# Moving a DRAM clear, two weight loads and the last block's normalisation into the prologue of a fused attention and expert kernel

## The edit

- The clear of `z_dram` is issued by the sync engine after three weight loads of the prologue, no longer in unit 0; its source is the first thing GpSimd makes. Six of the eight weight tables are loaded in the prologue (four before); the loads in unit 2 fall away.
- The values' constant fill moves from GpSimd to VectorE, the copy of the first transposed block from ScalarE to VectorE. The fourth block's moments and normalisation come forward, and its transposes leave step 0 for a place ahead of the steps. ScalarE clears both pairs of query buffers at its start.
- Routing goes from steps 7 to 14 to steps 5 to 11, the sends begin at step 12 (15 before), 6 per unit (7 before).
- The first lead of the maxima is 15 items (16 before), and in the last batch it falls from 24 to 20 items; `MAX_STEPS` becomes 58 (56 before), and what is counted from it moves too. Two output tasks move a step; the maxima of unit 1 are turned without their special place.

```diff
-    MAX_STEPS = (UNITS * ITEMS - AHEAD) // PER_STEP
+    LAST_BATCH = STEPS - G * QT
+    LAST_LEAD = 20
+    MAX_STEPS = (UNITS * ITEMS - LAST_LEAD + PER_STEP - 1) // PER_STEP
-    ROUTE_AT = (7, 8, 9, 11, 12, 13, 14)
-    PREFIX_AT = 10
-    SEND_AT = 15
-    VALUES_AT = (7, 26, 38)
+    ROUTE_AT = 5
+    PREFIX_AT = ROUTE_AT + 2
+    SEND_AT = ROUTE_AT + 7
+    VALUES_AT = (6, 26, 38)
-    SENDS = (2, 2, 2, 1)
-    SENT_AT = SEND_AT + 8
-    EARLY_WEIGHTS = 4
+    SENDS = (2, 1, 1, 2)
+    SENT_AT = SEND_AT + 10
+    EARLY_WEIGHTS = 6
+    CLEAR_BEHIND = 3
-    FIRST = ITEMS + 4
-    SECOND_ROW_AT = 2
+    FIRST = ITEMS + 3
 def first_item(t):
-    return FIRST + PER_STEP * t + min(t, 4) + min(max(0, (t - FFN_AT // 2) // 2), AHEAD - FIRST - 4)
+    return FIRST + PER_STEP * t + min(t, 5) + min(max(0, (t - FFN_AT // 2) // 2), AHEAD - FIRST - 5) \
+        - min(max(0, (t - LAST_BATCH) // 2), AHEAD - LAST_LEAD)
-        if kt == (2 if b == 1 else 1) and g == 1 and 1 <= b < B:
+        if kt == (1 if b == 2 else 2) and g == 1 and 1 <= b < B:
             tasks.append((t, "on_turn", b - 1))
-        if kt == 1 and g == 2 and 1 <= b < B:
+        if kt == (2 if b == B - 1 else 1) and g == 2 and 1 <= b < B:
             tasks.append((t, "wo", b - 1))
 # sync engine
             for w in range(EARLY_WEIGHTS):
+                if w == CLEAR_BEHIND:
+                    sp.wait_ge(pre_made, 2)
+                    sp.dma_start(z_dram.rearrange("(j p) r -> p j r", p=P), zs).then_inc(z_cleared, 16)
                 load_weights(w)
-                if u == 0:
-                    sp.wait_ge(pre_made, 2)
-                    sp.dma_start(z_dram.rearrange("(j p) r -> p j r", p=P), zs).then_inc(z_cleared, 16)
                 if u == 2:
-                    for w in range(EARLY_WEIGHTS, E - 2):
-                        load_weights(w)
                     sp.dma_start(wall[:, :, O_B2:WW], b2.partition_broadcast(P)).then_inc(w_in, 16)
 # TensorE, ahead of the steps
             task("max_t", 0)
+            turn_x(3)
 # VectorE
+            nc.vector.memset(vp[:], 2.0).then_inc(vp_set, 1)
+            dve.wait_ge(vp_set, 1)
+            nc.vector.memset(vp[:, 0:2 * QT * H // 2 * VB].rearrange("p (n t w) -> p n t w", t=3, w=VW)[:, :, 1, :], 0.0
+                             ).then_inc(vp_set, 1)
+            dve.wait_ge(xnT_full, 1)
+            nc.vector.tensor_copy(xnT[:, 0:S], bank(0)).then_inc(xnT_done, 1)
             first_moments(2)
+            first_moments(3)
 # ScalarE
-            clear_q(1, 0, 1)
-            turned_x(0)
+            clear_q(1)
+            clear_q(2)
 # GpSimd: zs made first; the order of the roots and norms
+            first_rstd(0)
+            pool.wait_ge(rstd_done, 1)
+            nc.gpsimd.memset(raw(kst[96:97, 0, :, :]), 1.0).then_inc(kst_ones, 1)
+            pool.wait_ge(kst_ones, 1)
+            first_rstd(1)
+            first_rstd(2)
+            norm(1)
+            first_rstd(3)
+            norm(2)
+            norm(3)
```

More of the change, by code:

```diff
@@ L125, in build @@
             continue
-        for at, kind in ((0, "x_turn"), (1, "affinity"), (6, "aff_turn")):
-            if t == at:
-                tasks.append((t, kind, 0))
+        if t in (0, 1):
+            tasks.append((t, ("affinity", "aff_turn")[t], 0))
         if t == PREFIX_AT:
@@ L253, in build @@
         vp_set = sem("vp_set")
-        qst_zero = [sem(f"qst_zero{pair}") for pair in (1, 2)]
+        qst_zero = sem("qst_zero")
         kst_ones = sem("kst_ones")
@@ L423, in place_q @@
                 if pair < QRING // 2:
-                    sp.wait_ge(qst_zero[pair - 1], (1, 4)[pair - 1])
+                    sp.wait_ge(qst_zero, pair)
                 else:
@@ L486, in turn_x @@
             def turn_x(b):
-                dst = bank((0, 1, PV, MISC)[b])
+                dst = bank((0, 1, PV, PV)[b])
                 if b >= 1:
@@ L491, in turn_x @@
                     pe.wait_ge(kd_done, 2)
+                if b == 3:
+                    pe.wait_ge(xnT_done, 3)
                 for c in range(QT):
@@ L495, in turn_x @@
                     mm = nc.tensor.transpose(dst[:, P * c:P * (c + 1)], xn[:, QT * b + c, :], ident[:])
-                mm.then_inc(misc_full if b == B - 1 else xnT_full, 1)
+                mm.then_inc(xnT_full, 1)
             def project(dst, w, b):
@@ L573, in weighted @@
                     pe.wait_ge(v_done, 1)
-                    pe.wait_ge(xnT_done, B - 1)
+                    pe.wait_ge(xnT_done, B)
                 elif kt == 0 and g == 0:
@@ L590, in task @@
                 dst = bank(MISC)
-                if kind == "x_turn":
-                    turn_x(B - 1)
-                    return
                 if kind == "max_t":
@@ L744, in _ @@
                 for j in range(4):
-                    if j == (1 if t == SECOND_ROW_AT else 3):
+                    if j == 3:
                         for kind, arg in tasks_at(t):
@@ L749, in _ @@
                         score(t, j)
-                        if more and first_item(t) + j < first_item(t + 1):
+                        if more and first_item(t) + j < min(first_item(t + 1), ITEMS * UNITS):
                             maxima_item(first_item(t) + j)
@@ L819, in task @@
                 m = number[kind, arg]
-                if kind in ("x_turn", "max_t", "affinity", "aff_turn", "on_turn", "values") or (kind == "wo" and arg < B - 1):
+                if kind in ("max_t", "affinity", "aff_turn", "on_turn", "values") or (kind == "wo" and arg < B - 1):
                     return
@@ L1027, in _ @@
             direct_k_low(3, bank(1))
-            first_moments(3)
             maxima(ITEMS)
@@ L1039, in _ @@
                 if t < MAX_STEPS:
-                    for n in range(first_item(t), first_item(t + 1)):
+                    for n in range(first_item(t), min(first_item(t + 1), ITEMS * UNITS)):
                         maxima(n)
-                if t in ROUTE_AT:
-                    routing(ROUTE_AT.index(t))
+                if ROUTE_AT <= t < ROUTE_AT + 7:
+                    routing(t - ROUTE_AT)
                 if t >= TABLES_AT:
@@ L1118, in turned_x @@
                 act.wait_ge(xnT_full, b + 1)
-                nc.scalar.activation(xnT[:, S * b:S * (b + 1)], bank((0, 1, PV)[b]), ACT.Copy).then_inc(xnT_done, 1)
+                nc.scalar.activation(xnT[:, S * b:S * (b + 1)], bank((0, 1, PV, PV)[b]), ACT.Copy
+                                     ).then_inc(xnT_done, 1)
             def high_part(b, which, src):
@@ L1161, in task @@
                     nc.scalar.activation(mT[:, arg % 2, :], src[0:4 * QT, 0:P], ACT.Copy).then_inc(misc_empty, 1)
-                elif kind == "x_turn":
-                    act.wait_ge(misc_full, m + 1)
-                    nc.scalar.activation(xnT[:, S * (B - 1):S * B], src, ACT.Copy).then_inc(misc_empty, 1)
                 elif kind == "values":
@@ L1227, in second_norm, with clear_q @@
                 nc.scalar.activation(zrow[:, c, 0:D], xn[:, c, :], ACT.Copy, scale=rstd2[:, c:c + 1]).then_inc(z_done, 1)
[L1229 to L1233, removed]
+            def clear_q(r):
+                dst = qst[:, 2 * r:2 * r + 2, :, :, :].rearrange("p u s j q -> p (u s j q)")
+                nc.scalar.activation(dst, oneF[:, 0:1].broadcast_to([P, 8 * S]), ACT.Copy, scale=0.0
+                                     ).then_inc(qst_zero, 1)
             act.wait_ge(consts_set, 1)
-            clear_q(1, 0, 1)
-            turned_x(0)
+            clear_q(1)
+            clear_q(2)
             direct_q_high(0, bank(4))
@@ L1253, in _ @@
             place_m(0)
-            for part in range(2):
-                clear_q(2, part, 4)
+            turned_x(3)
             for t in range(END + 1):
@@ L1280, in _ @@
                 u, kt = divmod(t, QT)
-                if t >= 1 and t - 1 != SECOND_ROW_AT:
+                if t >= 1:
                     for kind, arg in tasks_at(t - 1):
@@ L1289, in _ @@
                     for kind, arg in tasks_at(t - 1):
-                        if j == 0 and t >= 1 and kind == "max_t" and t - 1 != SECOND_ROW_AT:
+                        if j == 0 and t >= 1 and kind == "max_t":
                             place_m(arg)
[L1292 to L1296, removed]
                 if t == NORMS_AT:
@@ L1301, in _ @@
                     second_norm(c)
-                if t == ROUTE_AT[1]:
+                if t == ROUTE_AT + 1:
                     act.wait_ge(amax_done, 1)
@@ L1387, in sent @@
                 return min(NT, units * sum(SENDS) + sum(SENDS[:kt]))
[L1389 to L1402, removed]
             nc.gpsimd.memset(zs[:, :, 0:D], 0.0).then_inc(pre_made, 1)
```

## What the kernel has to compute

```python
xn = layernorm(x)
# banded attention
q, k, v = heads(xn @ Wq.T), heads(xn @ Wk.T), heads(xn @ Wv.T)
a = softmax(where(|i - j| <= 128, (q @ k.T) * 8 ** -0.5, -inf))
s = (a @ v) @ Wo.T
# every token goes to the expert of its largest affinity
aff = xn @ centroids.T;  e = argmax(aff);  alpha = sigmoid(aff[e])
h = relu((layernorm(xn) * ln_g[e] + ln_b[e]) @ w1[e].T + b1[e])
y = xn + h @ w2[e].T + b2[e]
out = x + s * silu(alpha * y + (1 - alpha) * xn)
```

## Where the time went without the edit

| | |
|---|---|
| profiled execution | 245.95 us, span 244.2 us |
| TensorE matmul busy | 223.1 us (91%) |
| ScalarE / VectorE / GpSimd busy | 173.1 / 163.4 / 140.9 us |
| chain that ended last | TensorE 72%, ScalarE 7%, DMA 7% |
| of it, the row of maxima (`qst<-mT`) | 6% |
| steps 0 to 31 | 27.4 to 119 us |
| experts | 119 to 165 us |

### One profiled run, no edit

The page is one execution under the profiler, slowest core; times in us unless marked ns, Lnnn a source line. Parts: engine busy times, 40 slices in busy tenths (PEclk is TensorE's granted clock), DMA queues, the critical chain, the costliest instruction groups (busy, mean ns, idle before and its releaser), DMA issues.

```text
span 244.2 us, 5383 instructions
## 1 busy us (share of the span) xinstructions
PE 223.1 (91%) x1743; PEld 159.8 (65%) x1743; DVE 163.4 (67%) x421; ACT 173.1 (71%) x442; POOL 140.9 (58%) x188
## 2 busy tenths in 40 slices
PE   7899788898589979999999999998999999999973
PEld 7446565465356546686599999996567666665432
DVE  4678855658659899657777767676766577763503
ACT  8357567688547746786678776778587797888861
POOL 8780789452316888872425454645635857864640
PEclk9999979999979999999999999999999999999998
DMA  6910000687973483629101111012953110104101
GB/s 187 377 34 23 17 8 1 100 81 155 136 198 107 101 122 94 211 74 236 30 13 34 34 35 43 32 37 76 218 93 84 39 46 4 35 11 133 44 0 46
DMA packets 31513, 20.44 MB, mean 84 GB/s; under 512 B 13072, under 2 KB 28560, under 8 KB 31488
## 3 DMA queue, kind: packets, MB, share of 16 engines
q1 hardware_dynamic: 29728, 17.43, 31.7%
q0 software_dynamic: 1248, 2.57, 3.5%
q10 hardware_dynamic: 512, 0.13, 0.3%
HBM read 9.74 MB, written 5.13 MB: 61 GB/s over the span
## 4 chain that ended last, share of the span: by engine, by line
PE 72%; ACT 7%; DMA 7%; DVE 4%; SPq 3%; issue 3%; POOL 2%; ACTq 0%; DVEq 0%
PE ps L564 15%; PE ps L580 13%; PE ps L541 11%; PE ps L641 8%; PE ps L653 8%; DMA qst<-mT 6%; SPq L414 3%; ACT probs L1140 3%; PE ps L699 3%; PE ps L503 2%; PE ps L499 2%; POOL xn L1370 1%; PE ps L659 1%; PE ps L515 1%; DMA qst<-qhl 1%
## 5 line engine op out<-in xcount | busy, mean ns | idle before, releaser
L1140 ACT ACTIVATE probs<-ps 128x256 f32<-128x256 f32 (+1 forms) x256 | 98.9, 446 | 42.0 <-PE ps L564 39.7
L816 DVE TENSOR_REDUCE mneg<-ps 128x1 f32<-128x320 f32 (+1 forms) x192 | 91.7, 529 | 37.8 <-PE ps L541 36.8
L564 PE MATMUL ps<-qst,kst 97*128 97x256 f32 (+1 forms) x256 | 89.1, 367 | 5.1 <-DMA qst<-mT 4.2
L564 PEld LDWEIGHTS ps<-qst,kst 97*128 97x128 f32 x256 | 48.2, 193 | 41.0 <-ACT probs L1140 22.0
L541 PE MATMUL ps<-kst,qst 96*128 96x320 f32 (+2 forms) x256 | 65.1, 305 | 1.7 <-DVE mneg L816 0.5
L1345 POOL TENSOR_SCALAR_AFFINE_SELECT probs<-probs 128x512 f32<-128x512 f32 x48 | 31.4, 654 | 38.7 <-ACT probs L1140 38.2
L541 PEld LDWEIGHTS ps<-kst,qst 96*128 96x128 f32 x256 | 45.9, 194 | 7.1 <-DVE mneg L816 2.6
L580 PE MATMUL ps<-probs,vp 128*32 128x256 f32 (+1 forms) x512 | 48.0, 450 | 0.7 <-POOL probs L1351 0.5
L1351 POOL TENSOR_SCALAR_AFFINE_SELECT probs<-probs 128x512 f32<-128x512 f32 x48 | 31.1, 647 | 14.8 <-ACT probs L1140 14.6
L1356 POOL DMA_INDIRECT f_dram<-ysb,dest x23 | 22.4, 975 | 25.2 <-DVE ysb L927 25.2
L641 PE MATMUL ps<-zT,pool_ws 128*128 (+1 forms) x184 | 24.5, 276 | 0.3 <-ACT khl L1198 0.3
(11 more groups left out here) (144 smaller groups left out, 246.1 us busy)
## 6 DMA issues: line engine op xcount, KB each, us to landing
wall<-in_w_ffn_dram SPq DMA_DIRECT2D x8, 514.0 KB, 5.0
qst<-qhl SPq DMA_DIRECT2D x84, 32.0 KB
kst<-khl SPq DMA_DIRECT2D x9, 256.0 KB, 6.7
xn<-in_x_dram SPq DMA_DIRECT2D x8, 256.0 KB, 3.1
z_dram<-pool_ws SPq DMA_DIRECT2D x1, 1483.5 KB, 11.4
pool_ws<-z_dram SPq DMA_DIRECT2D x1, 1483.5 KB, 7.8
zrow<-f_dram SPq DMA_DIRECT2D x4, 256.0 KB, 4.1
wall<-in_b_dram SPq DMA_DIRECT2D x1, 512.0 KB, 5.9
```

Of the source, the lines that this page charges most:

```text
L564: nc.tensor.matmul(ps[:, st_bank(n), 0:P * (hi - lo)], kst[0:97, b % 2, g, P * kt:P * (kt + 1)], qst[0:97, u % QRING, P // QB * lo:P // QB ...
L816: nc.vector.tensor_reduce(dst, src, AX.X, ALU.max, negate=True).then_inc(s_max, 1)
L1140: nc.scalar.activation(probs[:, t % RING, j, 0:P * (hi - lo)], ps[:, st_bank(n), 0:P * (hi - lo)], ACT.Exp, scale=SCALE).then_inc(exp_done, 1)
```

## Measured

New time over old: 0.9636, so faster.

The changed kernel takes 238.81 us (median of 4, 238.25 to 242.17) against 248.07 us for the kernel before on the same chip (246.76 to 255.54); the ratio is 0.9636, 95% interval 0.9581 to 0.9691. The profiled execution is 238.72 us against 245.95 us.

What follows compares the result with a forecast made beforehand. It took three hand-overs in the first 70 us, not one engine's total work, to hold the kernel where the change acts; 3.5 + 4 + 1 - 1.5 - 0.5 = 6.5 us off 245.95 gave 240 us, range 235.5 to 244.5.

Steps and rivals of the forecast that it cites:

- The clear and the row of maxima: Row landing at 60.72 us after 7.39 us beside the clear: wait falls to about 2.5 us, counted as 4 us gained.
- The early normalisation: Start of the kernel, late block of x: moments taken ahead bring the next keys' projection, at 40.53, about 3.5 us sooner.
- The prologue's extra work: VectorE in the prologue: another block's moments and a copy, 1.9 us of work, cost about 0.5 us.
- a remote risk of 5 us: Clear and two more weight tables still moving at 23.97: steps begin 5 us late, kernel takes 246 us.
- The stretch from that projection to the placed queries: Projections and twelve issues of 0.7 us each, 40.53 to 58.23 us: the change leaves them alone.
- The gain given back to GpSimd's sends: Sends of sorted rows: GpSimd already 8.7 us busy of 10, so part of the gain waits; 1.5 us given back.
- The last batch: Last batch: fewer maxima per step even TensorE's load against the exponentials, 1 us gained.

## Afterwards

### Why the prediction was right, and where its terms were off

The forecast was 240 us, 6.5 us off the profiled execution; measured were 238.81 us and 7.23 us off the profiled execution. The main cause of the gain is the clear's new place, the largest term of the forecast: a row of 8 KB that TensorE waits for no longer shares the DMA engines with the 1,483.5 KB clear, which is worth 4.0 us in the step that waited and 0.9 us of lowered clock in the next. The second is the early normalisation of the fourth block, 3.3 us by itself; of the start's gain the whole change keeps 2.5 us up to the step that waited. (TensorE's steps come in a fixed order, so that I tell them as passes 0 to 65, and compare the start of the weighted product that closes each.)

- **The clear and the row of maxima, forecast at 4 us.** Right, and a little small. The fourth row of maxima, 8 KB, took 7.39 us to land while the 1,483.5 KB clear was moving, and TensorE stood still for 3.21 us; behind it the granted clock was 0.92 and 0.91 of full speed for 20 us. In the changed kernel the pass that waited came 3.99 us sooner relative to the one ahead of it, and the next one another 0.87 (the weighted product between the two took 1.51 us at the lowered clock, 0.85 us in the changed kernel). The row itself landed in 2.1 us. With the clear alone put back the kernel took 242.0 us and the row 7.07 us; with the clear alone moved, out of the kernel before, the profiled execution fell from 245.95 to 241.78 us and the row landed in 1.9 us. No other part of the change touches the distance between those two passes: it is 1.99 us in every kernel with the early clear and 5.4 to 6.6 us in every one with the late clear. The useful estimate was TensorE's own idle time ahead of the score, not the 5.6 us by which the row's landing was longer than usual.
- **The early normalisation, forecast to bring the projection of the next keys 3.5 us forward.** Right. Done alone in the kernel before, it brings that projection 3.27 us forward (37.10 against 40.37 us) and pass 11 3.29. With it the stretch from 30 to 35 us, in which the clock had been 0.66, runs at 1.00.
- **The prologue's extra work, forecast at 0.5 us.** Its parts were missed, its net effect was small. The first score comes 2.07 us later than before (29.46 against 27.39 us): the first row of maxima is sent 1.86 us later (25.83 against 23.97 us) and then takes 3.59 us, as weights are still landing. I had added up VectorE's own new instructions and overlooked two things: VectorE's first normalisation took 2.50 us in place of 1.11, since GpSimd's fill of the keys' row of ones was moved beside it, and the two extra weight loads, of which I made a remote risk of 5 us, really cost 1.1 us in the profiled executions (with them back in unit 2 the kernel took 238.32 us). The steps that follow made it up: the projection of the next keys comes 3.13 us sooner (37.24 us), against 3.27 us with the early normalisation alone. That the fourth block's transposes left step 0 fits this, but no run moved them alone.
- **The stretch from that projection to the placed queries, which the forecast left alone.** This step failed: the lead of 3.13 us at the projection is 2.49 us at pass 11. The chain that ended last runs through GpSimd there: its root for the tokens' second normalisation, 2.94 us, ends at 39.6 us, ScalarE had waited 0.82 us for it and copies the projected keys only behind it, and TensorE stood 1.33 us ahead of the projection of the queries, 0.32 us in the kernel before. The link is read from the chain; no run moved this root.
- **The gain given back to GpSimd's sends, forecast at 1.5 us.** This step failed: nothing was given back there (what GpSimd did hold, the 0.6 us above, lies before the first send). A busy share of 8.7 us in 10 was read as a limit that the earlier passes would run into, but the kernel before ran through the same limit. From pass 13 to 32 it took 46.8 us, the kernel with the clear alone moved 46.35 us, and the changed kernel, with earlier routing and fewer sends per step, 46.32 us. Differences of this size prove little, as the changed kernel with only the last batch's lead altered took 47.04 us there. So the new order of routing and sends bought nothing measurable behind pass 13. In pass 13 itself the kernel with the clear alone moved waits 0.50 us for VectorE's maxima and the changed kernel doesn't, which the earlier routing may have bought; no run put the routing back alone.
- **The last batch, forecast at 1 us gained.** This step failed in its sign: passes 50 to 65 take 27.55 us, 26.77 before. Putting the lead of 24 back gives 0.36 us of it, the old places of the output tasks the other 0.42. My reading is that fewer maxima per step only moved work from steps in which TensorE was the limit into later ones, where the exponentials already were, so that spreading it had no slack to use. That is argued from the traces; the two costs are measured.

The two large misses (1.5 us too much given back, 1.8 us too much expected of the last batch) nearly cancelled. That the sum came within 0.7 us is in part luck; that the clear and the early normalisation carry the gain is not.

The Trainium skill's page "DMA: Bandwidth & Descriptors", section "Queues, rings and completion order", says that each DMA engine goes round the queues it has work for, a packet at a time. By that a queue of its own doesn't keep a small transfer off the engines that a large one uses. The trace agrees so far: the row was on ScalarE's queue, the clear on the sync engine's, and the row took 7.39 us in place of 1.8. It doesn't show the row taking turns with the clear: the row landed only behind the clear's end, by about 0.4 us in the kernel before and 0.2 us with the clear alone put back. Why it had to wait that long stays open.

### What to carry to other kernels

Ask of every large transfer whether a small one that an engine waits for can fall into its flight, whichever queue it is on, and move the large one to where nothing small is due; then look at what is due there: the early weights held up the first row, by 1.1 us. Price a wait by the idle time of the engine that waits (3.21 us here), plus what it loses at the lowered clock behind it (0.8 us in the same pass, 0.87 in the next). To judge a change of many parts, compare the start of one recurring instruction, pass by pass, in the two traces: the difference changes only where something was won or lost (two executions of equal code can still differ, here by 1.0 us at the start and 0.7 us between passes 13 and 21).

### What was not expected of the hardware

A GpSimd memset of a single partition holds up VectorE's normalisations. In the kernel before the four took 1.11 us; in the changed kernel they lie beside the memset and one of them takes 1.9 us. The memset itself takes 1.80 us in both. VectorE's normalisation in the changed kernel, by duration (ns min/median/max):

```profile
L1011 DVE TENSOR_SCALAR xn<-xn,mv,rstd x4: 328/1030/1905, 6.8 to 8.9; 128x128 f32<-128x128 f32 x4
```

the memset, from GpSimd's order:

```profile
6.80 1.80 POOL L1392 MEMSET kst<- 1x2048 f32 x1
```

and the normalisation in the kernel with the clear alone moved, whose memset came earlier, at 3.83 us:

```profile
L1012 DVE TENSOR_SCALAR xn<-xn,mv,rstd x4: 335/338/346, 7.2 to 7.9; 128x128 f32<-128x128 f32 x4
```

The Trainium skill's page "SBUF — State Buffer", section "Who interferes with whom", says that VectorE and GpSimd share a pair of ports which one instruction holds to its end, the other waiting, and counts `tensor_scalar` among the instructions that can take it. The trace agrees, with VectorE as the one that waits: the longest normalisation, 1,905 ns, is about as long as the memset's 1,799.

The time of one kernel differs from chip to chip. On the first chip the kernel before took 248.07 us, on the third 257.0 us at a mean granted clock of 0.91 to 0.96, while the changed kernel with its old last batch took 240.49 us there at 0.98 to 1.00. The ratio there, 0.9459, is lower than the 0.9636 of the first chip. My reading is that with the two long waits gone there was less behind which the clock could fall; no run tests it, and why that chip's clock falls more readily stays open.
